# Early transfers reordered, scatters in packs and attention a tick later in a two-layer mixture-of-experts block

**Trace summary.** The page is one execution under the profiler, slowest core; times in us unless marked ns, Lnnn a source line. Parts: engine busy times, 40 slices in busy tenths (PEclk is TensorE's granted clock), DMA queues, the critical chain, the costliest instruction groups (busy, mean ns, idle before and its releaser), DMA issues.

```text
span 286.6 us, 8180 instructions
## 1 busy us (share of the span) xinstructions
PE 254.0 (89%) x2842; PEld 236.5 (83%) x2842; DVE 130.6 (46%) x603; ACT 131.3 (46%) x289; POOL 132.4 (46%) x165
## 2 busy tenths in 40 slices
PE   4599899999999999999999999999999999999000
PEld 4137899999979998899979998899999999999000
DVE  4588857365512477026842279024631141141420
ACT  4455563555466364644457364654653433432000
POOL 7355073756472523755065531755067610550550
PEclk9999999999999999999999999999999999999655
DMA  6995086913741229222472227322383283222220
GB/s 204 353 303 194 18 176 212 224 60 99 159 122 48 73 57 194 71 71 67 68 181 66 58 74 153 101 85 58 84 184 93 84 161 117 76 76 76 91 73 9
DMA packets 61787, 33.48 MB, mean 117 GB/s; under 512 B 33267, under 2 KB 57652, under 8 KB 61750
## 3 DMA queue, kind: packets, MB, share of 16 engines
q1 hardware_dynamic: 56454, 22.47, 32.3%
q0 software_dynamic: 4096, 8.40, 10.0%
q10 hardware_dynamic: 1200, 2.10, 2.2%
HBM read 10.54 MB, written 15.07 MB: 89 GB/s over the span
## 4 chain that ended last, share of the span: by engine, by line
PE 64%; DVE 11%; issue 7%; DMA 6%; POOL 5%; ACT 3%; POOLq 0%; SPq 0%; ACTq 0%
PE bank L1161 27%; PE bank L1140 7%; PE bank L1141 7%; PE bank L1142 7%; POOL back L528 5%; PE bank L1094 3%; DMA back<-y_rows,slot_i 3%; PE bank L1186 3%; DMA b_raw<-in_L_ffn_b 2%; PE bank L1067 2%; ACT w_raw L622 1%; PE bank L1207 1%; PE bank L1201 1%; PE bank L1192 1%; PE bank L1199 1%
## 5 line engine op out<-in xcount | busy, mean ns | idle before, releaser
L1161 PE MATMUL bank<-w_s,h_s 128*128 128x128 f32 (+1 forms) x960 | 133.1, 282 | 0.8 <-DVE y_sb L874 0.7
L1161 PEld LDWEIGHTS bank<-w_s,h_s 128*128 128x128 f32 x960 | 116.9, 192 | 3.0 <-issue 2.2
L610 ACT ACTIVATE h_s<-bank 128x512 f32<-128x512 f32 x120 | 71.2, 593 | 75.9 <-PE bank L1142 73.4
L515 POOL DMA_INDIRECT x_rows<-x_s,slot_i x64 | 63.1, 986 | 75.4 <-issue 66.4
L528 POOL DMA_INDIRECT back<-y_rows,slot_i x64 | 60.9, 951 | 67.7 <-issue 40.1
L1140 PE MATMUL bank<-xT,w_s 128*128 128x128 f16 x480 | 86.7, 219 | 0.1
L1142 PE MATMUL bank<-xT,w_s 128*128 128x128 f16 x480 | 86.8, 219 | 0.0
L1141 PE MATMUL bank<-xT,w_s 128*128 128x128 f16 x480 | 86.7, 219 | 0.0
L1140 PEld LDWEIGHTS bank<-xT,w_s 128*128 128x128 f16 (+1 forms) x480 | 47.8, 100 | 2.2 <-issue 1.2
L1141 PEld LDWEIGHTS bank<-xT,w_s 128*128 128x128 f16 (+1 forms) x480 | 46.9, 98 | 2.0 <-issue 1.3
L1142 PEld LDWEIGHTS bank<-xT,w_s 128*128 128x128 f16 (+1 forms) x480 | 46.9, 98 | 0.0
(11 more groups left out here) (126 smaller groups left out, 232.2 us busy)
## 6 DMA issues: line engine op xcount, KB each, us to landing
y_rows<-y_sb SPq DMA_DIRECT2D x56, 128.0 KB, 1.9
w_raw<-in_L_ffn_W ACTq DMA_DIRECT2D x2, 1024.0 KB, 7.6
w_s<-in_L_ffn_W SPq DMA_DIRECT2D x8, 256.0 KB, 5.2
x_rows<-nought SPq DMA_DIRECT2D x2, 960.0 KB, 8.6
res<-in_L_attn_x SPq DMA_DIRECT2D x4, 256.0 KB, 5.4
x_rows<-x_s,slot_i POOLq DMA_INDIRECT x64, 2.8
back<-y_rows,slot_i POOLq DMA_INDIRECT x64, 2.5
out<-res SPq DMA_DIRECT2D x3, 256.0 KB, 2.2
```

The costliest lines, as they stand in the source:

```text
L515: g.indirect_dma_start(x_rows[u % ROOMS], bass.IndirectOffsetOnAxis(ap=slot_i[:, l, c, t:t + 1], axis=0), x_s[:, t, :, :].rearrange("p h d ...
L610: s.activation(h_s[:, q % 3, :], up_ps[q % 3][:, :], ACT.Relu).then_inc(e_hi, 1)
L1161: r = mm(o[:, 0:D], h_s[:, q % 3, c * P:(c + 1) * P], w2_s[c][:, bass.ds(e, D)], start=(c == 0), stop=(u > 0 and j < E and c == CH - 1), s ...
```

**Old kernel.**

- time, median of 3 runs: 289.02 us (288.21 to 290.37)
- profiled execution: 288.52 us, its span 286.6 us
- TensorE matmul busy: 254.0 us, 89%
- VectorE, ScalarE, GpSimd busy: 130.6, 131.3, 132.4 us
- granted TensorE clock, mean: 0.966
- transfers: 33.48 MB, mean 117 GB/s

**Task.**

```python
def ffn(x):                       # 2048 tokens, 8 experts, top 2
    logits = x @ W_router + b_router
    w = softmax over the two largest logits of each token
    return sum over e of w[:, e] * (relu(x @ W1[e] + b1[e]) @ W2[e] + b2[e])   # 128 -> 512 -> 128

def attn(x):
    q, k, v = split(x @ Wqkv + bqkv)
    q, k = q / norm(q), k / norm(k)
    return (q * sum over tokens of (k * v)) @ Wout + bout

x = x + 0.5 * ffn(layernorm(x))
x = x + attn(layernorm(x))
x = x + 0.5 * ffn(layernorm(x))
```

**Modification.**

- The load of the second half of the first weights stands at ScalarE's tick 3 instead of ahead of the first tick.
- The load of the second batch entry's input and those of the second bias wait for the first half of the first weights; the blanking of `x_rows` and the second weights' loads stand behind them.
- ScalarE takes one square root of a one-column tile before the first tick.
- The second bias's two splits stand two ticks later.
- In units 1 to 3 the scatter waits, after four of its eight transfers, until these have landed. In units 4 to 7 and in unit 0 nothing changes.
- All of the attention's steps from the transposition on stand one tick later, and with them the second layer's routing.

```diff
-    ATT = dict(first=0, second=1, stats=2, var=3, norm=4, bias=6, turn=7, xT=8, kv=9, v=10, query=9, q=10, qq=11,
-               kk=12, kxv=14, inverse=15, sums=17, weight=18, project=20, out=21)
+    ATT = dict(first=0, second=1, stats=2, var=3, norm=4, bias=6, turn=8, xT=9, kv=10, v=11, query=10, q=11, qq=12,
+               kk=13, kxv=15, inverse=16, sums=18, weight=19, project=21, out=22)
-    ROUTE_LEN, PICK_LEN, ATT_LEN = 6, 5, 23
+    ROUTE_LEN, PICK_LEN, ATT_LEN = 6, 5, 24
...
+        warm = sb("warm", [P, 1])
...
             sp.dma_start(b_r[:, :], row(b_router).to_broadcast((P, E))).then_inc(br_in, 16)
+
+            sp.wait_ge(w1_in[0], 16)
+            load_x(1)
             sp.wait_ge(bias_room, 2)
             for half in (0, 32):
                 sp.dma_start(b2_raw[half:half + 1, :], b2.rearrange("(a e) d -> a (e d)", a=1)).then_inc(b2_in, 16)
             sp.wait_ge(consts, 6)
             load_blank(0)
-            load_x(1)
             load_down(0)
             load_down(1)
...
                 for n, (t, c) in enumerate(itertools.product(range(bs[0] * TB, (bs[-1] + 1) * TB), range(2))):
+
+                    if l == 0 and u and n == PACK:
+                        pool.wait_ge(s_done[u], 16 * n)
                     g.indirect_dma_start(x_rows[u % ROOMS], bass.IndirectOffsetOnAxis(ap=slot_i[:, l, c, t:t + 1], axis=0),
...
             load_up(0)
-            load_up(1)
+
+            act.wait_ge(is_warm, 1)
+            s.activation(warm[:, :], warm[:, :], ACT.Sqrt).then_inc(is_warm, 1)
             for n in range(TICKS):
+                if n == 3:
+                    load_up(1)
...
-                if n == 10:
+                if n == 12:
                     b2_high()
...
             v.memset(b1_raw[:, :], 0.0).then_inc(bias_room, 1)
+            v.memset(warm[:, :], 1.0).then_inc(is_warm, 1)
             v.memset(b2_raw[:, :], 0.0).then_inc(bias_room, 1)
...
-                if n == 11:
+                if n == 13:
                     b2_low()
```

More of the change, by code:

```diff
@@ L266, in macaron @@
         b1_lo = sem("b1_lo")
+        is_warm = sem("is_warm")
         u_pos = sem("u_pos")
```

**After the run.** Slower: a run takes 0.52% more time than it did.

| | before | after |
|---|---|---|
| time, median of 42 runs each | 289.98 us (287.62 to 293.73) | 291.79 us (288.59 to 295.91) |
| ratio after / before | | 1.0052, 95% interval 1.0031 to 1.0073 |
| profiled execution, its span | 288.52 us, 286.6 us | 292.12 us, 290.2 us |
| TensorE matmul busy | 254.0 us | 255.9 us |

By the ratio the kernel became slower by 0.5%, 1.5 us, where 4.0 us less had been forecast. The ratio is of the fast runs alone, those within 1.5% of the fastest of their kernel, while the medians are of all runs and lie 1.8 us apart. The two profiled executions differ by 3.6 us. So they tell where time goes, and the ratios tell how much.

The account below looks back on a forecast made before the run. TensorE, busy nearly without a gap from 20 us, was taken to set the end through its first fold's start and its waits; 2.0 + 0.5 + 1.5 = 4.0 us off 289.0 gave 285.0 us, range 282.8 to 287.6.

Parts of the forecast that it names:

- the pause that "just fits": GpSimd's scatters in three units: some 2 us each, tightest in unit 2 between 59.2 and 61.75 us; nothing for the time.
- the start's gain of 2.5 us: Kernel start: 2.0 us from an earlier first bias and first fold, plus 0.5 us from the second bias's later copy.
- the attention's 1.5 us: Attention's transposition on TensorE: a tick later, its four waits for ScalarE's norm, 1.7 us together, should go; gain 1.5 us.
- The start gains 2.0 us: First fold on TensorE: other transfers held back, first bias about 2 us earlier, router's chain following; gain 2.0 us.
- The second bias two ticks later gains 0.5 us: ScalarE's 1.04 us copy at 20.04 us, two ticks later, no longer holds up the first sorted tile; gain 0.5 us.
- The forecast way to the other side: Strongest adverse case: late second half of first weights costs 3 us, pause delays first gather and attention 1.5 us; 289.5 us.

**Why the prediction was wrong.**

The main cause of the measured slowdown (291.79 against 289.98 us, ratio 1.0052) is the pause that the scatter of the third unit (unit 2) makes after four of its eight transfers. In the profile after it takes 5.63 us on GpSimd. The scatter therefore issues its last transfer at 64.7 us, 4.5 us later than in the same kernel without pauses; the gather of the first unit's results starts at 65.99 us instead of 61.75 us before and 63.75 us in the change without pauses. VectorE waits 2.80 and 4.09 us for the gathered rows, and the copies that empty TensorE's banks stand behind these waits in its program. With the pauses taken out of the whole change the ratio was 0.9979 (0.9943 to 1.0016); with the pause in the third unit only it was 1.0119 (1.0070 to 1.0167); with the pauses in the second and fourth units only it was 0.9982 (0.9946 to 1.0017). So within the whole change it is this one pause, and against the change without pauses it costs 0.7%, 2.1 us. Two points stay open. Put into the kernel before by themselves, the pauses gave 1.0014 (0.9980 to 1.0049), less than the 2.1 us, although the trace has the same late gather and a wait of 1.55 us on TensorE. And the one pause alone gave more, 1.0119, than all three in the whole change, 1.0052.

The pause turned the sign, but it is the smaller part of the miss. By the ratios the prediction was off by 5.5 us (1.5 us lost instead of 4.0 us gained). With the pauses taken out the change gained 0.6 us, so some 3.4 us of the miss are gains at the start and in the attention that did not arrive. The steps that failed are therefore three: the pause that "just fits", the start's gain of 2.5 us, and, by the traces, most of the attention's 1.5 us.

Point by point:

1. **"A pause costs GpSimd some 2 us and just fits": wrong, and this turned the sign.** The place was named rightly: in the kernel before GpSimd has 2.59 us between that scatter and the gather. The prediction gives no row for the 2 us; the nearest is the median time from issue to landing on the page before, 2.8 us for these transfers. This place is slower. By the packets in the trace of the kernel before, the fourth transfer of that scatter is issued at 53.08 us and its last packet ends at 56.33 us, 3.25 us later; in the three traces that pause there, the fifth transfer is issued 1.4 to 1.7 us behind the fourth's last packet. An estimate from these numbers is a pause of 3.7 us, which is already more than the 2.59 us of slack. In the kernel after it was longer still: issued at 54.29 us, last packet at 59.45 us, 5.16 us later, and the fifth transfer went out at 60.89 us. Over all eight traces that time is 3.2 to 5.4 us, and long ones occur without a pause too. Unit 1's transposing loads are under way then (issued from 51.4 to 56.3 us, 6.6 us to landing). In the kernel before no engine waited for these scatters until the load of unit 2 at 73.4 us, so how slow they were cost nothing and showed in no wait. The page "DMA: Bandwidth & Descriptors" of the Trainium skill ("Anatomy of one DMA") gives a fixed part of about 2.0 us for a transfer that GpSimd issues; the nine pauses in these traces took 2.5 to 5.6 us, and they begin 1 us after the fourth issue, so the traces are well above that figure. That the transposing loads are what slows the landing was not tested.

2. **"The start gains 2.0 us": the cause was right, the gain did not arrive.** The prediction took an earlier first fold for an earlier end. The bias did come earlier, and the first fold started at 8.86 instead of 10.60 us. But TensorE then ran more of its folds at the slow rate: four of 1.7 to 2.07 us instead of two of 2.04 and 1.80, against 1.12 us for the later ones. In five traces with the reordered start the first fold began at 9.11 us on average and the first tile at 21.32 us; in three without it at 10.22 and 21.43 us. So 1.1 us earlier became 0.1 us earlier. The number of slow folds was 4, 4, 4, 3 and 2 with the new start and 3, 2 and 2 with the old. What TensorE did before the rise differs: 8.9 us from the first fold on in the kernel after, 4.1 us before. The page "TensorE: Matmul & The Clock Gate" of the Trainium skill ("Part 1: The HAM clock gate") says that an idle TensorE starts slow and that the count of slow matmuls varies from run to run of one kernel. No kernel was traced twice here, but the five traces that share the new start differ in the same way, with 4, 4, 4, 3 and 2 slow folds. Why three of these five had more slow folds than any with the old start is open, so it may be the earlier start or chance.

3. **"The second bias two ticks later gains 0.5 us": wrong, it costs about 1.1 us.** Its split on VectorE, 1.22 us, had stood at 22.96 us, with 0.93 us of idle VectorE behind it before unit 1's choice of experts. Now it stands at 28.01 us, close ahead of that choice, whose mask TensorE waits for: 1.39 instead of 0.60 us. From the first tile to that matmul it is 9.10 us in the three traces with the old place and 10.19 to 10.21 us in the five with the new. Of this 1.1 us the wait for the mask is 0.8 us. I had looked only at the engine that the step left, not at where it landed. With nothing but the reordered start (the loads, the early square root and the second bias's splits) put into the kernel before, the ratio was 1.0002 (0.9967 to 1.0036), neither the 2.5 us of gain nor a loss that the times can show.

4. **"The attention a tick later gains 1.5 us": the waits went, but others came.** TensorE's four waits for ScalarE's norm, 1.7 us together, are gone. The wait of 0.49 us in the first attention is gone and nothing replaced it. In the three later ones the wait of 0.40 us for the norm and one of 0.22 us on `y_sb` became a single one of 0.80 to 0.86 us on `y_sb`. The second layer's routing had moved by the same tick. Its placing of tiles (five steps, started from 113.67 to 114.78 us), which on VectorE had stood ahead of the attention's statistics, now stands between them and the variance, closer ahead of the copy that empties the bank. Measured by the start of the gathers of units 1 and 4, three periods take 98.8 to 99.0 us in the three traces with the old ticks and 99.1 to 99.2 us in the five with the new. Net: 0.5 us gained and about 0.25 us lost. With nothing but this tick put into the kernel before, the ratio was 0.9959 (0.9918 to 1.0000). That is too wide to size it and does not exclude the forecast 1.5 us (0.995); that most of the gain is missing rests on the traces.

5. **The forecast way to the other side** (289.5 us) had two halves: the pause delays the first gather and so the attention by 1.5 us, and the second part of the first weights comes 3 us late. The first half came true, with about 2.1 us. The second did not: there is no such wait in the trace.

The sum, as the traces have it on average: the start 0.1 us gained and 1.1 us lost, the attention 0.3 us gained, the pause 2.7 us lost (2.1 us with the low clock of one trace taken off); together 3.4 us, beside the 3.6 us between the two profiled executions. Cut at marks that both have, these 3.6 us are 0.3 us up to the first tile, 1.1 us from there to the second unit's counting matmul, 1.9 us from there to the gather of unit 1, 0.3 us from there to the gather of unit 4, and nothing behind it. The ratio of the runs gives only 1.5 us, so the traces overstate at least one of these terms; which one is open.

**What to carry to other kernels.**

Before a wait for a transfer is put into the program, its landing must be read at that place: a latency that nobody waits for is in no row of waits, and a median over 64 transfers hides the late landings. The transfer's own packets still show it (3.25 us here, before anything waited). An in-order queue hands a pause on to whatever stands behind it (scatter, gather, weighted sum, copy out of the bank, product), so the slack that counts is the 2.59 us ahead of the next item, not the idle half of the engine. When a step is moved by ticks, look at what it is then ahead of on every engine that carries a part of it.

**What the hardware showed that I had not expected.**

- A wait of TensorE of 1.96 us in the middle of the kernel was followed once by a granted clock of 0.50 from 81.8 to 85.2 us, with eight matmuls in 2.02 instead of 1.15 us. In the whole change, a wait of 1.92 us at the same place left it at 1.00. The mean granted clock of each execution suggests how often this happens. It is 0.963 in the trace with that stretch and 0.966 to 0.972 in the other seven. Among all executions it is 0.960 to 0.963 in 14 of the 62 with the pause in the third unit (10 of 44 on record of the whole change, 2 of 12 with the pauses alone, 2 of 6 with this pause alone), and in 1 of the 100 on record of kernels without it. So the pause seems to bring a stretch of low clock on in about a quarter of its executions. Only one of these was traced, so where the low clock fell in the others is not shown.
- The last slow fold began between 11.9 and 17.1 us in the eight traces, and the first clock record within it. An earlier first matmul did not bring an earlier end of it.
